# Two weight units quantised half a unit apart in whole passes, and the softplus maximum on ScalarE

### Which function is being tuned?

```python
# feed-forward, after a layer norm; w1, w2: 1376 x 512, w3: 512 x 1376
def nf4_quant_dequant(w):                # blocks of 64 values
    absmax = max(abs(block)); normalized = block / absmax
    idx = searchsorted(bounds, normalized)        # 15 edges, 16 codes
    return NF4_CODE[idx] * absmax
h = silu(x @ dq1.T) * (x @ dq2.T)
return h @ dq3.T

# state-space, after a layer norm
delta = softplus(dt @ Wdt.T + dt_bias)
state = exp(delta * A) * state + (delta * u) * B      # over time, 1024 x 16 states
y = sum_n(state * C)
```

### Which lines change?

`LATE` keeps its order, but its even and its odd units form two lists. The first list starts with 8 edges alone; then the lists alternate edge by edge until one runs out. Where the edge before belongs to the other unit, an edge is one VectorE instruction on the whole tile; otherwise it stays two halves. The constants of `plan()` are new. The sum's offset is put into the first term of the early units, so that their scaling is a plain product, and that of the early W3 blocks is one instruction each. The softplus maximum moves from VectorE (`delta_max`) to ScalarE (Relu), and one table set that holds exp and log is loaded ahead of the scan loop.

```diff
+LEAD = 8
+def interleave():
+    a, b = ([(u, i) for u in range(k, len(LATE), 2) for i in range(EDGES_N)] for k in range(2))
+    mixed = [x for pair in itertools.zip_longest(b, a[LEAD:]) for x in pair if x is not None]
+    return a[:LEAD] + mixed
+ORDER = interleave()
...
 def plan():
-    gate_up, turn, part = 6, 2, 3
+    step, gate_up, turn, part = 1.55, 7.0, 2.4, 0.9
...
             def edge(t):
-                u, i = divmod(t, EDGES_N)
+                u, i = ORDER[t]
...
-                for w, used in enumerate(mark_used):
-                    part = half_of(acc, w)
-                    if i == 0:
-                        V.tensor_scalar(part, half_of(mark, w), step, STEP_SUM, ALU.mult, ALU.add).then_inc(used, 1)
-                    else:
-                        dve.wait_ge(used, t)
-                        V.scalar_tensor_tensor(part, half_of(mark, w), step, part, ALU.mult, ALU.add).then_inc(used, 1)
+                    V.tensor_scalar(acc, mark, step, STEP_SUM, ALU.mult, ALU.add).then_inc(done, 2)
+                elif ORDER[t - 1][0] != u:
+                    dve.wait_ge(done, 2 * k)
+                    V.scalar_tensor_tensor(acc, mark, step, acc, ALU.mult, ALU.add).then_inc(done, 2)
+                else:
+                    for w in range(2):
+                        part = half_of(acc, w)
+                        dve.wait_ge(done, 2 * k - 1 + w)
+                        V.scalar_tensor_tensor(part, half_of(mark, w), step, part, ALU.mult, ALU.add).then_inc(done, 1)
...
-                for g in range(4):
-                    w = W3G[:, g, h * P:h * P + n].rearrange("p (b k) -> p b k", k=BLK // 2)
-                    ins = V.scalar_tensor_tensor(w, w, STEP_SUM, AMX[:, g, per * h:per * h + nb].unsqueeze(2)
-                                                 .broadcast_to([P, nb, BLK // 2]), ALU.add, ALU.mult)
-                ins.then_inc(w3_dq, 1)
+                w = W3G[:, :, h * P:h * P + n].rearrange("p g (b k) -> p g b k", k=BLK // 2)
+                V.tensor_tensor(w, w, AMX[:, :, per * h:per * h + nb].unsqueeze(3).broadcast_to([P, 4, nb, BLK // 2]),
+                                ALU.mult).then_inc(w3_dq, 1)
...
-            def delta_max(k):
-                dve.wait_ge(abs_done, k + 1)
-                if k >= 2:
-                    dve.wait_ge(d_done, k - 1)
-                V.tensor_scalar(MXB[:, k % 2, :], bank(6 + k % 2), CP[:, k // NB, 5:6], 0.0, ALU.add, ALU.max).then_inc(mx_done, 1)
...
                     A.activation(buf, bank(6 + k % 2), ACT.Abs, bias=CP[:, k // NB, 5:6]).then_inc(abs_done, 1)
+                    A.activation(MXB[:, k % 2, :], bank(6 + k % 2), ACT.Relu, bias=CP[:, k // NB, 5:6]).then_inc(mx_done, 1)
...
+            A.preload_act_table_set("natural_log_exp_and_others")
             SP_AT = (10, 11, 12)
```

More of the change, by code:

```diff
@@ L6 @@
 import itertools
+import math
 from contextlib import ExitStack
@@ L48 @@
 LATE_STEPS = EDGES_N * len(LATE)
+LEAD = 8
[4 more added lines that the diff above has]
+ORDER = interleave()
+FIRST = {LATE[u]: t for t, (u, i) in enumerate(ORDER) if i == 0}
+LAST = {LATE[u]: t for t, (u, i) in enumerate(ORDER) if i == EDGES_N - 1}
+TURN = [sum(v % 2 == u % 2 for v, _ in ORDER[:t]) for t, (u, i) in enumerate(ORDER)]
 W3_EARLY_AFTER = {0: (0, 1), 1: (2, 3)}
@@ L58, in plan @@
 def plan():
-    gate_up, turn, part = 6, 2, 3
-    at_, pe = {}, 0
-    for u, unit in enumerate([(W12, 0)] + LATE):
+    step, gate_up, turn, part = 1.55, 7.0, 2.4, 0.9
+    at_, pe = {}, 0.0
+    after = lambda us: math.ceil(us / step)
+    for unit in [(W12, 0)] + LATE:
         m, k = unit
-        pe = max(pe, EDGES_N * u) + turn
-        at_["evac", unit] = pe
+        pe = max(pe, (LAST.get(unit, -2) + 2) * step) + turn
+        at_["evac", unit] = after(pe)
         if m == W12:
@@ L68, in plan @@
                 pe += gate_up
-                at_["hidden", k, b] = pe + 1
+                at_["hidden", k, b] = after(pe) + 1
             if k in W3_EARLY_AFTER:
-                at_["evac_early", k] = pe + 1
+                at_["evac_early", k] = after(pe) + 1
         for rng, i in Y_AFTER.get(unit, ()):
-            pe += -(-part * (Y_RANGES[rng][1] - Y_RANGES[rng][0]) // 4)
-            at_["out", rng, i] = pe + 1
+            pe += part * (Y_RANGES[rng][1] - Y_RANGES[rng][0])
+            at_["out", rng, i] = after(pe) + 1
     return at_
@@ L307, in build @@
             sem(n) for n in ("am_done", "w3_v", "e_term", "e_add", "w3_dq", "w3_tr", "w3_ev", "mark_done"))
-        mark_used = [sem("mark_used_lo"), sem("mark_used_hi")]
+        edge_done = [sem("edge_done_a"), sem("edge_done_b")]
         nf_v, dq_done, dq_tr, dq_ev, gu_ps, silu_done, ht_done, y_ps, x_ffn = (
@@ L604, in edge @@
             def edge(t):
-                u, i = divmod(t, EDGES_N)
-                unit = LATE[u]
+                u, i = ORDER[t]
+                unit, k, done = LATE[u], TURN[t], edge_done[u % 2]
                 mark, acc = like(MARK[:, t % NMARK], unit), like(NACC[:, u % 2], unit)
@@ L610, in edge, with scale_codes @@
                 step = float(STEPS[i]) / 2
-                if i == 0 and u >= 2:
-                    if LATE[u - 2][0] == W12:
+                if i == 0:
+                    if u >= 2 and LATE[u - 2][0] == W12:
                         dve.wait_ge(dq_done, 2 * (LATE[u - 2][1] + 1))
-                    else:
-                        dve.wait_ge(w3_dq, sum(len(PAIRS[k]) for k in range(LATE[u - 2][1] + 1)))
-                for w, used in enumerate(mark_used):
-                    part = half_of(acc, w)
-                    if i == 0:
-                        V.tensor_scalar(part, half_of(mark, w), step, STEP_SUM, ALU.mult, ALU.add).then_inc(used, 1)
-                    else:
-                        dve.wait_ge(used, t)
-                        V.scalar_tensor_tensor(part, half_of(mark, w), step, part, ALU.mult, ALU.add).then_inc(used, 1)
-            def scale_codes(h, acc, fused):
+                    elif u >= 2:
+                        dve.wait_ge(w3_dq, sum(len(PAIRS[p]) for p in range(LATE[u - 2][1] + 1)))
+                    V.tensor_scalar(acc, mark, step, STEP_SUM, ALU.mult, ALU.add).then_inc(done, 2)
[7 more added lines that the diff above has]
+                        V.scalar_tensor_tensor(part, half_of(mark, w), step, part, ALU.mult, ALU.add).then_inc(done, 1)
+            def scale_codes(h, acc):
                 n, am = ht_rows(h), AM[0:ht_rows(h), h % RING]
@@ L632, in scale_codes @@
                     scale = am[:, 0, w * (E // BLK):(w + 1) * (E // BLK)].unsqueeze(2).broadcast_to([n, E // BLK, BLK])
[L633 to L636, removed]
+                    V.tensor_tensor(dst, src, scale, ALU.mult).then_inc(dq_done, 1)
             def w3_finish_early(h):
@@ L675, in _ @@
             dve.wait_ge(e_add, EDGES_N - 1)
-            scale_codes(0, codes((W12, 0)), True)
+            scale_codes(0, codes((W12, 0)))
             normalise(1)
@@ L680, in _, with finish_unit @@
                 w3_finish_early(p)
[L681 to L688, removed]
+            def finish_unit(unit):
+                u = LATE.index(unit)
+                dve.wait_ge(edge_done[u % 2], 2 * (TURN[LAST[unit]] + 1))
+                if unit[0] == W12:
+                    scale_codes(unit[1], like(NACC[:, u % 2], unit))
+                else:
+                    w3_finish(unit[1], like(NACC[:, u % 2], unit))
+            for t in range(LATE_STEPS + 1):
+                if t < LATE_STEPS:
+                    edge(t)
+                for unit in LATE:
+                    if t == LAST[unit] + 1:
+                        finish_unit(unit)
+                for h in range(2, NH):
+                    if t == max(0, FIRST[W12, h] - 8):
+                        scaled(h)
+                    if h >= 4 and t == FIRST[W12, h] - 12:
+                        prepare(h)
                 for h, b in itertools.product(range(NH), range(NB)):
@@ L694, in _ @@
                         out_tile(rng, j)
[L695 to L701, removed]
             for rng in range(1, NR):
                 for i in range(NT):
-                    if AT["out", rng, i] > LATE_STEPS:
+                    if AT["out", rng, i] > LATE_STEPS + 1:
                         out_tile(rng, i)
@@ L793, in _ @@
                 V.tensor_copy(CR[:, n, :], bank(2 * (n % 3), 2)).then_inc(c_ev_dve, 1)
-                if n == 7:
-                    dve.wait_ge(bs_done, 2)
-                    delta_max(0)
                 if n == 11:
@@ L808, in _ @@
                 if k + 1 < NK:
-                    if n == 9:
-                        delta_max(k + 1)
                     if n == 13:
@@ L1055, in signs @@
                     A.activation(like(dst, EARLY[u]), like(EMARK[:, s % 2], EARLY[u]), ACT.Copy,
-                                 scale=float(STEPS[i]) / 2).then_inc(e_term, 1)
+                                 scale=float(STEPS[i]) / 2, bias=0.0 if i else STEP_SUM).then_inc(e_term, 1)
             def mark(t):
```

(5 more changed lines are left out.)

### What does the profiler show before the change?

How to read it: one execution, slowest core, us unless ns; L and a number is a source line. 1 busy time by engine, 2 the same in 40 slices (tenths; PEclk the granted TensorE clock), 3 DMA queues, 4 the chain that set the end, 5 groups by cost and what they waited for, 6 DMA issues and landing times.

```text
span 1532.6 us, 13690 instructions
## 1 busy us (share of the span) xinstructions
PE 1260.6 (82%) x3960; PEld 522.0 (34%) x3960; DVE 1191.3 (78%) x1764; ACT 787.7 (51%) x940; POOL 557.3 (36%) x566
## 2 busy tenths in 40 slices
PE   5778888886777878897999588787777778788998
PEld 3433333323333333343444122222222222234643
DVE  5978888867999999974424699999999999923311
ACT  1148888887878788851111555545544644400100
POOL 0276666631000000000000077777777777720000
PEclk9959999998888989998999699889989989999799
DMA  6000000000000000003000000000010000020000
GB/s 240 1 1 2 1 2 2 2 2 14 15 28 14 14 11 1 0 1 125 0 0 0 0 1 0 1 0 1 0 55 0 1 0 1 0 94 1 1 28 27
DMA packets 16745, 26.24 MB, mean 17 GB/s; under 512 B 7488, under 2 KB 7744, under 8 KB 15904
## 3 DMA queue, kind: packets, MB, share of 16 engines
q1 hardware_dynamic: 16672, 25.37, 4.8%
HBM read 23.13 MB, written 2.10 MB: 16 GB/s over the span
## 4 chain that ended last, share of the span: by engine, by line
PE 24%; POOL 15%; issue 10%; DVE 7%; ACT 1%; POOLq 0%; DVEq 0%; ACTq 0%
POOL arena L991 14%; PE psum L1400 7%; DVE arena L778 4%; PE psum L1500 4%; PE psum L1446 3%; PE psum L1461 2%; PE psum L1350 2%; PE psum L1484 1%; PE psum L1365 1%; PE psum L1475 1%; PE psum L1390 1%; PE psum L1208 1%; DVE arena L437 0%; PE psum L1495 0%; PE psum L1439 0%
## 5 line engine op out<-in xcount | busy, mean ns | idle before, releaser
L1446 PE MATMUL psum<-arena 128*128 128x512 f32 x512 | 313.8, 698 | 98.6 <-POOL arena L991 97.8
L991 POOL TENSOR_TENSOR arena<-arena 128x512 f32<-128x512 f32 x256 | 328.7, 1289 | 95.3 <-DVE arena L778 94.5
L778 DVE TENSOR_TENSOR_SCAN arena<-psum,arena 128x512 f32<-128x512 f32 x256 | 310.6, 1214 | 0.0
L1182 ACT ACTIVATE psum<-arena 128x512 f32<-128x512 f32 x256 | 175.7, 691 | 224.9 <-DVE arena L778 200.7
L1068 ACT ACTIVATE arena<-arena 128x1024 f32<-128x1024 f32 (+2 forms) x210 | 221.9, 1106 | 29.4 <-DVE arena L622 19.4
L622 DVE SCALAR_TENSOR_TENSOR arena<-arena 128x512 f32<-128x512 f32 (+2 forms) x392 | 231.1, 658 | 0.5 <-ACT arena L1068 0.3
L550 DVE TENSOR_REDUCE arena<-psum 128x1 f32<-128x512 f32 x256 | 169.8, 685 | 41.5 <-PE psum L1251 39.2
L1365 PE MATMUL psum<-arena 128*128 128x512 f32 (+1 forms) x352 | 172.0, 651 | 28.5 <-ACT arena L1103 28.5
L1446 PEld LDWEIGHTS psum<-arena 128*128 128x128 f32 x512 | 96.3, 214 | 253.4 <-POOL arena L991 226.5
L771 DVE TENSOR_TENSOR arena<-arena,psum 128x512 f32<-128x512 f32 x256 | 170.1, 665 | 2.7 <-PE psum L1439 2.3
L890 POOL TENSOR_TENSOR arena<-arena 128x4 f32<-128x4 f32 x8 | 9.1, 1142 | 435.7 <-DVE arena L442 435.7
(11 more groups left out here) (153 smaller groups left out, 1524.4 us busy)
## 6 DMA issues: line engine op xcount, KB each, us to landing
arena<-w SPq DMA_DIRECT2D x20, 256.0 KB, 3.0
arena<-w_in SPq DMA_DIRECT2D x1, 4096.0 KB, 13.0
arena<-w SPq DMA_DIRECT2D x1, 2752.0 KB, 17.9
arena<-x SPq DMA_DIRECT2D x2, 1024.0 KB, 9.0
arena<-arena SPq DMA_DIRECT2D x128, 1.0 KB, 1.7
arena<-w_out SPq DMA_DIRECT2D x1, 2048.0 KB, 8.8
arena<-lora_b SPq DMA_DIRECT2D x1, 2048.0 KB, 9.5
out<-arena SPq DMA_DIRECT2D x8, 256.0 KB, 2.0
```

Source lines behind the costliest of these rows:

```text
L778: V.tensor_tensor_scan(HS[m % 4], bank(3 + m % 3), DB[m % 3], 0.0, ALU.mult, ALU.add)\
L991: G_.tensor_tensor(G[:, m % GN, :], HS[m % 4], CR[:, m % NS, b * S:b * S + S], ALU.mult).then_inc(g_done, 1)
L1182: A.activation(bank(3 + m % 3), D[:, k % 2, :], ACT.Exp, scale=AC[:, NS * (k // NB) + n:NS * (k // NB) + n + 1])\
L1446: T.matmul(bank(6 + k % 2), ident, G[:, m % GN, :], start=(n == 0), stop=(n == NS - 1)).then_inc(ysum, 1)
```

### How long did it take before?

| | before |
|---|---|
| time, median of 3 runs | 1534.45 us (1534.12 to 1534.9) |
| the profiled execution: its time, its span | 1534.38 us, 1532.6 us |
| busy: TensorE matmul, VectorE, ScalarE, GpSimd | 1260.6, 1191.3, 787.7, 557.3 us |
| mean granted TensorE clock | 0.91 of full speed |

### What did the forecast say?

VectorE was taken to bound quantisation and scan, with TensorE only behind the last weight units. 1534.5 - 6 (quantisation) - 10.5 (scan) - 1 (first maximum and early scaling) = 1517 us, range 1508 to 1527 us.

### What happened to the run time?

New time over old: 1.0065, so slower.

The kernel became slower: 1544.1 us (median of 5 runs, 1542.76 to 1545.77) against 1534.45 us, a ratio of 1.0065 with a 95% interval of 1.005 to 1.008. The profiled execution spans 1544.0 us where the one before spans 1532.6 us.

The account below looks back on a forecast made before the run.

Parts of the forecast that it names:

- VectorE bounds both stages where the change acts: Late weight quantisation and scan: VectorE limits both, busy 49.91 of 50 us and 10.00 of 10 us.
- A milder loss would be queues that stall in order on the new slots: Engine queues at the new slots: in-order stalls, a smaller loss, no size given; slower overall had chance 0.07.
- The rival that the forecast priced: Quantisation: passes cost 1281 ns without overlap, 187 take 18 us more, kernel near 1541 us; slower overall had chance 0.07.
- A gain of 6 us, not 15: Quantisation: path before the last first-layer unit's last edge falls from 221 to 215 us; VectorE's surplus behind is hidden by TensorE.
- 1 us for the early scaling: Early units: the merged scaling, together with the first softplus maximum, gives about 1 us.
- The first term: Quantisation: a whole pass costs an estimated 1.147 us against 1.228 us for two halves, 0.08 us less.
- The second term: Quantisation: interleaving moves the last first-layer unit's last edge from 180th to 187th, edges counted at 1.228 us.
- The scan, 10 to 11 us: Scan loop: fifteen softplus maxima leave VectorE, 0.66 to 0.73 us apiece after overlap, saving 10 to 11 us.
- table loads shorten nothing by themselves: Scan, ScalarE: it has room for the Relu, and table loads that vanish there bring no time by themselves.

### Why was the prediction wrong?

The forecast was 1517 us, 17 us faster; measured were 1544.1 us, 10 us slower. The main cause is the new constants of `plan()`: they move the places where ScalarE and VectorE take up TensorE's results from 9 and 15 edges (growing to 20 and 26) behind a unit's scaling to 8 and 12, and the two engines stand still in their fixed lists. With the old constants put back, and all else of the change kept, the kernel took 1519.04 us, 25 us less. With the new constants alone, the kernel before took 1557.32 us, 23 us more. That is one cause shown from both sides. How it divides among the slots is only half known: with the slots of the SiLU and the product alone put back to 9 and 15 edges, the kernel took 1530.53 us, 13.6 us less than the changed one.

**"VectorE bounds both stages where the change acts": true of the kernel before, but in the quantisation no longer of the kernel after. This step failed.** VectorE was busy 49.91 of 50 us there before and 46.94 us after. All that followed for the quantisation was a sum of VectorE's own time. The forecast set it against ScalarE's and TensorE's busy time, 41.94 and 41.67 of 50 us, and put nothing into the sum for their waits. But room on average is not room at a given place of a list. After the change the eight edges behind a unit's scaling were over before TensorE had done the first half of its `gate_up`, and the next four edges, 4.63 us, were over before the second half, about 8 us. VectorE waited 27.8 us for the SiLU, against 4.1 us before, ScalarE 65.1 us for TensorE, against 24.0 us, and in turn TensorE 54.5 us for VectorE's scaled codes, against 20.8 us. The three engines waited for one another in a ring. The constants stood in the diff. How many edges they leave between the scaling and the product could have been counted, and laid against `gate_up` in the trace before: 15.5 us for one unit, so about 7.8 us for its second half, while the four edges between the two slots take 4 x 1.228 = 4.9 us.

**"A milder loss would be queues that stall in order on the new slots": the right mechanism, named and not priced.** It was put down as milder than passes without overlap. It is 25 us of the 27 us between forecast and measurement; without it the kernel took 1519.04 us, near the forecast. The rival that the forecast priced, passes of 1281 ns without overlap, did not come: a pass lasted 1216 ns, and 161 of them filled 188.4 us, 1.170 us each.

The Trainium skill, "TensorE: Matmul & The Clock Gate", in the section "Architectural detail: the array is 16× 32×32, not 1× 128×128", says that the queues of ScalarE and VectorE are strictly first in, first out. The trace agrees: ScalarE had signs to write and wrote none during its 4.04 us before the SiLU; right behind, VectorE waited 0.41 us for the next sign.

**"A gain of 6 us, not 15" in the quantisation: without the new constants the net was right, but by luck: both of its terms were too large.** The forecast let whole passes save 15 us and let the later place of the last first-layer unit, seven edges further back, take 9 us again. With the old constants put back, order, passes and merged early scaling together moved the start of the projection behind the feed-forward layer from 721.4 us (the kernel before with the softplus change alone) to 714.2 us, 7.2 us; the forecast had 6, and some part of 1 us for the early scaling. The first term: a pass was put at 0.08 us less than two halves and filled 0.066 us less. With the old constants and halves in place of passes the projection started at 723.4 us, so the passes were worth 9.2 us of that start, where 187 edges at 0.08 us would be 15. The second term: the seven edges were put at 7 x 1.228 = 8.6 us, and the new order cost 2.0 us (721.4 to 723.4 us), early scaling included. The errors cancelled; why the second term came out so small was not run. A slip in the working changes little: 1216 less 67 ns is 1.149 us, not 1.147 us.

The Trainium skill, "VectorE: DVE Perf Modes", in the section "The TRN2 errata — SBUF-src ops pay a fixed extra latency per instruction", describes the cost of an instruction as a fixed part and one that grows with its length, and says that large tiles pay the fixed part once. The trace agrees: 681 ns for 512 elements, 1216 ns for 1024. Since neighbours overlap, less of that fixed part could be saved than the durations say: two halves filled 1.232 us and a pass 1.166 us.

**The scan, 10 to 11 us: right in kind, a little large.** In the changed kernel the scan from first to last start took 460.9 us instead of 469.0; with the softplus change alone it took 460.0 us, and the kernel 1524.66 us, 9.3 us less. That table loads shorten nothing by themselves agrees with the profile: ScalarE was 224.9 us idle before the exponentials of the scan, and is 248.2 us idle now.

### What carries over to other kernels?

Where engines work through fixed lists, a change of the step's length or of the constants that place cross-engine work has to be priced as latency: count the steps between a producer's start and the place of its consumer, and lay them against the producer's time in the trace. The busy shares of the kernel before did not show it here, since an engine that waits in its list delays all that stands behind, and the engine it waits for is then starved in turn. The late slots, up to 26 edges, left the bounding engine full (49.91 of 50 us in the old order of the units, 49.76 in the new) and were the faster ones in both orders. They made TensorE wait instead: from 380 to 720 us it waited 24.5 us for ScalarE's copies in the new order, against 6.8 us with the early slots. But TensorE was not the engine that bounds there.

### What did the runs show of the hardware that was not expected?

Behind waits TensorE ran at times on its lower clock. A unit's eight transposes took 1.04 us before at 538.08 us, where TensorE came straight from matmuls, and 1.97 us after at 531.64 us, behind a wait of 2.55 us. The windows of these two stretches, before and after (start and end, length; busy us and number of TensorE's matmuls, its weight loads, VectorE, ScalarE, GpSimd; granted clock, DMA share, GB/s):

```profile
538.08:539.12 1.04, 1.03 (x9) 0.79 (x7) 1.04 (x4) 0.28 (x2) 0.00 (x0) 1.00 0.00 0
```

```profile
531.64:533.61 1.97, 1.97 (x8) 1.57 (x8) 1.97 (x4) 0.60 (x1) 0.00 (x0) 0.50 0.13 27
```

The granted clock is 1.00 in one and 0.50 in the other, the levels of 2.4 and 1.2 GHz. Of the 11 units' transposes two took 1.97 us in the kernel before and six in the one after. It adds about 0.9 us for each of them, in the loop that the engines wait in. The length of the wait alone does not decide it. Behind a longer one, 3.08 us, the next unit of after ran at the full clock (first row), and the transposes took 1.26 us.

The clock counts for more in the matmuls that follow. Behind the slow transposes `gate_up` took 16.00 us at a granted clock of 0.87, behind the fast ones 15.70 us at 0.89; with the old constants put back, a unit at 613.50 us took 14.00 us at 1.00 (second row).

```profile
556.81:558.07 1.26, 1.26 (x8) 0.84 (x8) 1.12 (x2) 0.92 (x2) 0.00 (x0) 1.00 0.00 0
```

```profile
613.50:627.50 14.00, 14.00 (x33) 6.35 (x34) 13.86 (x16) 12.74 (x13) 0.00 (x0) 1.00 0.00 0
```

The clock does not explain the difference between the kernels before and after. Their mean granted clock was 0.91 in both profiled executions, and `gate_up` of the nine units from (W12, 1) to (W12, 9) took 16.0 us on average before and 15.9 us after.
